# Two passes with weights by type: 16 whole chunks and a pair of half chunks in place of 18 whole chunks

**Profiler page.** How to read it: one execution, slowest core, us unless ns; L and a number is a source line. 1 busy time by engine, 2 the same in 40 slices (tenths; PEclk the granted TensorE clock), 3 DMA queues, 4 the chain that set the end, 5 groups by cost and what they waited for, 6 DMA issues and landing times.

```text
span 2443.2 us, 51787 instructions
## 1 busy us (share of the span) xinstructions
PE 2355.5 (96%) x18964; PEld 1544.5 (63%) x18965; DVE 1180.6 (48%) x2340; ACT 1082.1 (44%) x2082; POOL 293.1 (12%) x466
## 2 busy tenths in 40 slices
PE   6999999998999799999999999999999999989998
PEld 2444688885877544444444888888544444458886
DVE  5553355446889543333332445445444444444443
ACT  3553355443666443333332444433344454446662
POOL 0000000002333000000000111110000000004565
PEclk9999999999999899999999999999999999989997
DMA  3330011102333231121110233342111111012334
GB/s 122 104 103 35 27 53 52 34 18 55 88 95 84 58 129 60 37 72 47 43 43 35 92 116 112 116 145 76 61 52 35 34 34 34 34 52 80 104 98 119
DMA packets 165285, 170.63 MB, mean 70 GB/s; under 512 B 98932, under 2 KB 143348, under 8 KB 156164
## 3 DMA queue, kind: packets, MB, share of 16 engines
q1 hardware_dynamic: 139300, 80.87, 11.3%
q0 software_dynamic: 20720, 72.47, 8.8%
q10 hardware_dynamic: 5104, 15.12, 2.0%
HBM read 107.57 MB, written 51.38 MB: 65 GB/s over the span
## 4 chain that ended last, share of the span: by engine, by line
PE 86%; SPq 4%; ACT 4%; issue 2%; DVE 2%; DMA 2%; POOL 1%; POOLq 0%; DVEq 0%; ACTq 0%
PE ps L731 32%; PE ps L748 25%; PE ps L995 14%; PE ps L1114 4%; PE ps L1126 4%; PE ps L984 3%; SPq L500 2%; SPq L499 2%; DMA arena<-in_x 1%; ACT arena L1300 1%; ACT misc L1301 1%; PE ps L1150 1%; PE ps L1009 1%; SPq L580 1%; PE ps L823 0%
## 5 line engine op out<-in xcount | busy, mean ns | idle before, releaser
L731 PE MATMUL ps<-xh,arena 128*128 (+1 forms) x5376 | 909.1, 312 | 18.2 <-DVE xh L1538 10.3
L748 PE MATMUL ps<-misc,arena 128*128 128x256 f16 (+1 forms) x4128 | 726.0, 312 | 9.1 <-DVE misc L1701 6.0
L731 PEld LDWEIGHTS ps<-xh,arena 128*128 (+1 forms) x5376 | 527.5, 98 | 290.4 <-issue 25.5
L748 PEld LDWEIGHTS ps<-misc,arena 128*128 (+1 forms) x4128 | 401.8, 98 | 224.0 <-issue 7.0
L1705 DVE SCALAR_TENSOR_TENSOR misc<-ps,misc 128x256 f16<-128x256 f32 (+1 forms) x480 | 254.9, 531 | 494.0 <-ACT misc L1227 492.2
L1227 ACT ACTIVATE misc<-ps 128x256 f16<-128x256 f32 (+1 forms) x480 | 225.0, 469 | 527.1 <-PE ps L731 527.1
L995 PE MATMUL ps<-arena 128*128 128x512 f16 x1536 | 337.2, 379 | 0.0
L995 PEld LDWEIGHTS ps<-arena 128*128 128x128 f16 x1536 | 148.0, 98 | 172.9
L1952 DVE TENSOR_TENSOR arena<-misc,arena 128x512 f16<-128x512 f32 x128 | 88.6, 692 | 229.0 <-ACT arena L1361 229.0
L1699 DVE TENSOR_TENSOR arena<-ps,misc 128x256 f32<-128x256 f32 (+1 forms) x208 | 105.2, 506 | 144.0 <-ACT misc L1223 143.0
L1223 ACT ACTIVATE misc<-ps 128x256 f32<-128x256 f32 (+1 forms) x208 | 93.5, 449 | 162.4 <-PE ps L731 162.3
(11 more groups left out here) (248 smaller groups left out, 2136.0 us busy)
## 6 DMA issues: line engine op xcount, KB each, us to landing
wstage<-in_m_w POOLq DMA_DIRECT2D x16, 1024.0 KB, 5.7
parts_d<-misc POOLq DMA_DIRECT2D x64, 256.0 KB, 2.5
arena<-src_d SPq DMA_DIRECT2D x64, 256.0 KB, 3.8
src_d<-misc SPq DMA_DIRECT2D x24, 512.0 KB, 3.1
arena<-parts_d ACTq DMA_DIRECT2D x12, 1024.0 KB, 7.9
wstage<-in_c_wi POOLq DMA_DIRECT2D x6, 1024.0 KB, 5.5
wstage<-in_r_w POOLq DMA_DIRECT2D x5, 1024.0 KB, 5.5
cexp_d<-misc SPq DMA_DIRECT2D x18, 256.0 KB, 2.5
```

Source lines behind the costliest of these rows:

```text
L731: last = mm(ps[:, bank, col:col + p.n], weight(off, half, g, wp, k * F + f * 128), xh[:, xp, k, ds(start, p.n)], start=(k == 0 and n == 0) ...
L748: last = mm(ps[:, 4 + 2 * half + m, 0:p.n], weight(place[0], half, 2 if p.gated else 1, wp, f * D + m * 128), hid[:, st % 4, hp, 0:p.n], s ...
```

**Timings so far.**

- median of 3 runs: 2444.25 us (2439.24 to 2452.64)
- profiled execution: 2444.82 us, span 2443.2 us
- TensorE busy: 2355.5 us, 96% of the span
- VectorE, ScalarE, GpSimd busy: 48%, 44%, 12%
- granted TensorE clock, mean: 0.986
- share of the chain that ended last: PE 86%, SyncE's queue 4%, ACT 4%, DVE 2%

**Reference program.**

```python
# stage "ce": gated feed-forward, one set of weights per type
expert_out = (gelu(x @ Wi0[type]) * (x @ Wi1[type])) @ Wo[type]         # 256 -> 1024 -> 256
# a shared gated pass, a gate from the first token, attention, residual
...
# stage "ee": two experts per type, a and b = a + 1
out_a = relu(x @ expert_wi[type]) @ expert_wo[type]
out_b = relu(x @ expert_wi[type + 1]) @ expert_wo[type + 1]
expert_out = out_a * wa + out_b * wb
# three shared passes, a gate, a router, eight experts with capacity
...
```

**Patch.**

`ce` and `ee` run over 16 whole chunks and then a pair: two half chunks of 128 columns (two positions), each with its own start and weights, side by side in one step. Each matmul of the pair has 128 columns in place of 256, and there is one set for each half. The positions are ordered anew: of each type the sequences that fill whole chunks come first, and the left-over ones (one or two of a type) follow at the end. This takes more VectorE operations before the order (`tbl` with `T_PERM`) is known. The tables of starts and offsets are made later, as `chunk_tables`, in a step of the first pass; the waits on `tables` are gone. The pair's output is scaled, copied into `gate_in` and stored in two halves, the second store after the first has landed. In `ee` the last whole chunks are written out in place of a loop.

```diff
-NCH = (B + TYPES * (GB - 1)) // GB
+NFULL = B // GB
+CP = CH // 2
...
-        ce = FfnPass("ce", NCH // 2, CH, True, True, False, C_EXP, 9, cexp_d, 0)
+        ce = FfnPass("ce", NFULL // 2 + 1, CH, True, True, False, C_EXP, 9, cexp_d, 0)
...
-        ee = FfnPass("ee", NCH, CH, False, True, True, E_EXP, 24, src_d[0], 0)
+        ee = FfnPass("ee", NFULL + 1, CH, False, True, True, E_EXP, 24, src_d[0], 0)
...
                 if not fresh:
                     sp.wait_ge(s["x_lo"], g * 2 + (u - 1))
-                    sp.wait_ge(s["tables"], 1)
...
+                def pair_store():
+
+                    for h in range(2):
+                        first = sp.value_load(tbl[0:1, T_POS + NFULL + h:T_POS + NFULL + h + 1], min_val=0, max_val=B) * S
+                        if h == 0:
+                            sp.wait_ge(p.feat_done, p.nfeat)
+                        else:
+                            sp.wait_ge(p.st, 16 * (NFULL + 1))
+                        sp.dma_start(p.out_d[:, :, ds(first, CP)], outb[:, :, h * CP:(h + 1) * CP]).then_inc(p.st, 16)
...
                 if p is cs:
-                    pe.wait_ge(s["tables"], 1)
+                    pe.wait_ge(s["perm"], 1)
...
+                def pair_place():
+
+                    return [(pe.value_load(tbl[0:1, c + T_START:c + T_START + 1], min_val=0, max_val=NT),
+                             pe.value_load(tbl[0:1, c + at_off:c + at_off + 1], min_val=0, max_val=6 * SLOT))
+                            for c in (NFULL, NFULL + 1)
+                            for at_off in ((T_OFFE if p.two_experts else T_OFFC),)]
+
+                def parts(place):
+
+                    if isinstance(place, list):
+                        return [(off, start, h * CP, CP) for h, (start, off) in enumerate(place)]
+                    return [(*place, 0, p.n)]
...
-                        for k in range(KC):
-                            for n, (wp, xp) in enumerate(SPLIT):
-                                last = mm(ps[:, bank, col:col + p.n], weight(off, half, g, wp, k * F + f * 128),
-                                          xh[:, xp, k, ds(start, p.n)],
-                                          start=(k == 0 and n == 0), stop=(k == KC - 1 and n == 2))
+                        for off, start, c0, width in parts(place):
+                            for k in range(KC):
+                                for n, (wp, xp) in enumerate(SPLIT):
+                                    last = mm(ps[:, bank, col + c0:col + c0 + width], weight(off, half, g, wp, k * F + f * 128),
+                                              xh[:, xp, k, ds(start, width)],
+                                              start=(k == 0 and n == 0), stop=(k == KC - 1 and n == 2))
...
-                        for n, (wp, hp) in enumerate(SPLIT):
-                            last = mm(ps[:, 4 + 2 * half + m, 0:p.n],
-                                      weight(place[0], half, 2 if p.gated else 1, wp, f * D + m * 128),
-                                      hid[:, st % 4, hp, 0:p.n], start=(f == 0 and n == 0),
-                                      stop=(f == FC - 1 and n == 2))
+                        for off, _start, c0, width in parts(place):
+                            for n, (wp, hp) in enumerate(SPLIT):
+                                last = mm(ps[:, 4 + 2 * half + m, c0:c0 + width],
+                                          weight(off, half, 2 if p.gated else 1, wp, f * D + m * 128),
+                                          hid[:, st % 4, hp, c0:c0 + width], start=(f == 0 and n == 0 and c0 == 0),
+                                          stop=(f == FC - 1 and n == 2), skip_group_check=width < p.n)
...
-                    with pe.Fori(GATE_AT + 2, p.iters - 1) as i:
+                    for i in range(GATE_AT + 2, NFULL - 1):
                         body(i, False)
+                    body(NFULL, True, pair=body(NFULL - 1, False, to_pair=True))
+                elif p is ce:
+                    with pe.Fori(1, NFULL // 2 - 1) as i:
+                        body(i, False)
+                    body(NFULL // 2, True, pair=body(NFULL // 2 - 1, False, to_pair=True))
...
-            v.tensor_copy(starts[:, 1:2], cnt[:, 0:1])
-            link(v.tensor_tensor(starts[:, 2:3], cnt[:, 0:1], cnt[:, 1:2], ALU.add))
-            link(v.tensor_tensor(tmp3[0:B, :], ps[0:B, 1, 0:TYPES], starts[0:B, :], ALU.add))
+            lt = scr[:, 0:3 * 16].rearrange("p (t j) -> p t j", t=TYPES)
+            link(v.tensor_tensor(lt, scr[:, 64:80].unsqueeze(1).to_broadcast([128, TYPES, 16]),
+                                 cnt.unsqueeze(2).to_broadcast([128, TYPES, 16]), ALU.is_lt))
+            link(v.reduce_sum(whole, lt, AX.X))
+            link(v.scalar_tensor_tensor(rest, whole, -float(GB), cnt, ALU.mult, ALU.add))
+            v.tensor_scalar(part, rest, 1.0, None, ALU.is_ge)
+            link(v.tensor_scalar(extra, rest, 3.0, None, ALU.is_ge))
+            link(v.tensor_tensor(part, part, extra, ALU.subtract))
+
+            link(v.tensor_tensor(all_part, col(part, 0), col(part, 1), ALU.mult))
+            link(v.tensor_tensor(all_part, all_part, col(part, 2), ALU.mult))
+            v.tensor_tensor(col(part, 0), col(part, 0), all_part, ALU.subtract)
+            link(v.tensor_tensor(col(extra, 0), col(extra, 0), all_part, ALU.add))
+            v.tensor_tensor(nchunks, whole, extra, ALU.add)
+            link(v.tensor_tensor(left, rest, part, ALU.mult))
+            link(v.tensor_tensor(cap, cnt, left, ALU.subtract))
+            v.tensor_copy(starts[:, 1:2], col(cap, 0))
+            link(v.tensor_tensor(starts[:, 2:3], col(cap, 0), col(cap, 1), ALU.add))
+            link(v.tensor_tensor(total, starts[:, 2:3], col(cap, 2), ALU.add))
+            v.tensor_copy(col(left_at, 0), total)
+            link(v.tensor_tensor(col(left_at, 1), total, col(left, 0), ALU.add))
+            link(v.tensor_tensor(col(left_at, 2), col(left_at, 1), col(left, 1), ALU.add))
+            link(v.tensor_tensor(jump, left_at, cap, ALU.subtract))
+            link(v.tensor_tensor(jump, jump, starts, ALU.subtract))
+
+            link(v.tensor_tensor(tmp3[0:B, :], ps[0:B, 1, 0:TYPES], cap[0:B, :], ALU.is_ge))
+            link(v.tensor_tensor(tmp3[0:B, :], tmp3[0:B, :], jump[0:B, :], ALU.mult))
+            link(v.tensor_tensor(tmp3[0:B, :], tmp3[0:B, :], starts[0:B, :], ALU.add))
+            link(v.tensor_tensor(tmp3[0:B, :], tmp3[0:B, :], ps[0:B, 1, 0:TYPES], ALU.add))
             link(v.tensor_tensor(tmp3[0:B, :], tmp3[0:B, :], type_oh, ALU.mult))
...
+                    if p.dynamic and i == p.iters - 1:
+                        for h in range(2):
+                            b0 = dve.value_load(tbl[0:1, T_POS + NFULL + h:T_POS + NFULL + h + 1], min_val=0, max_val=B)
+                            last = v.tensor_copy(gate_in[:, p.feat, :, ds(b0, nb // 2)], outb[:, :, h * CP:(h + 1) * CP:S])
+                            if h == 0:
+                                link(last)
+                        last.then_inc(p.feat_done, 1)
+                        return
...
-                        if p is cs and i == 0 and 2 <= st < 6:
-                            (pair_weights, identities, masks, bias_scale)[st - 2]()
+                        if p is cs and i == 0 and 2 <= st < 7:
+                            (chunk_tables, pair_weights, identities, masks, bias_scale)[st - 2]()
```

More of the change, by code:

```diff
@@ L244, in build @@
             "iotas", "dve", "small_in", "bias_in", "order_oh", "order_mm", "soft_sub", "soft_exp",
-            "tables", "perm", "consts",
+            "perm", "consts",
             "w_first_in0", "w_first_in1", "w_first_in2", "w_first_hi", "w_first_lo", "w_in0", "w_in1", "w_hi", "w_ready", "x_half", "x_in0", "x_in1", "x_hi", "x_lo",
@@ L284, in __init__ @@
                 self.nst = iters if two_experts else 2 * (self.i0 + iters)
+                self.last_steps = 16
+                if dynamic and not two_experts:
+                    self.last_steps, self.nl2, self.nev, self.nst = FC, self.nl2 - 1, self.nev - 1, self.nst - 1
+                self.nfeat = self.nst
+                if dynamic:
+                    self.nst += 1
             def bank(self, st, gate):
@@ L337, in build @@
         loads += [(a["e_swi"][1], E_SHARE[1][0], SW, None), (a["e_swo"][1], E_SHARE[1][1], SW, None)]
-        loads += [(a["e_swi"][2], E_SHARE[2][0], SW, (ce.l2, 2 * ce.iters)), (a["e_swo"][2], E_SHARE[2][1], SW, None)]
+        loads += [(a["e_swi"][2], E_SHARE[2][0], SW, (ce.l2, ce.nl2)), (a["e_swo"][2], E_SHARE[2][1], SW, None)]
         for e in range(E2):
@@ L546, in stores @@
                     z_load(0, 1)
-                    with sp.Fori(GATE_AT, p.iters) as i:
+                    with sp.Fori(GATE_AT, NFULL) as i:
                         store(i, 0, i)
+                    pair_store()
+                elif p is ce:
+                    with sp.Fori(0, NFULL // 2) as i:
+                        store(i, 0, i * 2)
```

(101 more changed lines are left out.)

**Forecast.** TensorE was taken to set the pace where the change acts. Savings of 12.1 + 17.2 = 29.3 us less 5.1 us of costs gave -24 us, so 2420 us, range 2411 to 2446.

**Outcome.** The edit hardly moved the run time (-0.25%).

The changed kernel takes 2440.69 us, the kernel before 2447.3 us (medians of 20 runs each), a ratio of 0.9975 with an interval of 0.9964 to 0.9986: faster by 6.1 us (3.4 to 8.8), where 24 were forecast. The executions of one kernel scatter by some 8 us either way with the granted clock of TensorE (its mean over the execution, as a share of full speed): in 20 executions of the changed kernel the clock was 0.981 to 0.989, and the time 2448.5 to 2433.0.

What follows compares the result with a forecast made beforehand.

Steps and rivals of the forecast that it cites:

- the sign of every term: Whole kernel: savings of 12.1 us in `ce` and 17.2 in `ee`, against 5.1 us of added costs.
- the price of a half-width product: In the pairs of `ce` and `ee`: 65 ns for each 128-column product, so 18.7 and 25.0 us for the pairs.
- The rival that the forecast named: In the pairs: register operations and loads run serially, 107 ns a half-width product, about 2449 us; slower given 0.12.
- The later start: At the start: some 17 more linked VectorE operations cost about 3 us, tables made later in the shared pass 1.5 us.
- The tail of `ce`: At the end of `ce`: the second value load and feature copy cost some 0.6 us.

**Why the prediction was wrong.**

**What held.** TensorE sets the pace in both passes with weights by type (`ce` and `ee`), and in each of them two whole chunks are exchanged for one pair of half chunks. The change is faster, 2440.69 us against 2447.3, and the sign of every term was right.

**The step that failed: the price of a half-width product.** The prediction took 57 ns for a product of 128 columns from a stage with fixed addresses (its two rows, 0.45 us apart, give 59), saw register operations of 46 ns ahead of the loads, and put 65 ns for both. With fixed addresses the 57 is right (55.8 measured); the 8 ns put on top for the register operations are what failed. The pair runs at 85 to 90 ns a product once it is under way. So `ce` gains 7.6 us in place of 12.1, and `ee` 41.9 - 33.4 = 8.5 us by its steps (32 whole-chunk steps of 1.31 us against 16 steps of the pair of 2.09 us) in place of 17.2. Together that is 13 of the 18 us by which the forecast (24 us saved) was off.

**The cause: register operations on TensorE's path of instructions.** The weights' place depends on the type, so two of three products need an address worked out first. With the same products and loads and the addresses written as constants a product takes 55.8 ns, and the kernel 2413.84 us (ratio to the kernel before 0.9864, where the change alone has 0.9975); with a third register operation for three products it takes about 130 ns, and the kernel 2471.08 us (ratio 1.0097), slower than with 18 whole chunks. In both kernels that have them this is 130 ns for one register operation. At 256 columns three products last 3 x 109 = 328 ns, and two operations at 130 ns, 260 ns, fit behind them; at 128 columns three products last 167 ns, and the operations show. The error of method: the 46 ns in the record were taken for the price, and the pace of the whole chunks could not show the real one, since it lies below what their columns take.

**The rival that the forecast named** was that operations and loads run one after the other until a half costs a whole, 107 ns. Half of the mechanism was right: the register operations do set the pace, but the loads do not add to it. The 87 ns lie between the two prices.

**Weight loads are not the limit.** The Trainium skill, in TensorE: Matmul & The Clock Gate, section Back-to-back issue gap, gives some 81 ns for a product of 128 columns in a sustained stream of loads and products. That is near the 87 ns measured here, but with constant addresses 384 such products of the pair in `ee`, each with its own load, ran at 55.8 ns, so this trace disagrees. It agrees with the 56 ns that the same section of the Trainium skill gives for an isolated product, with no load counted.

**The later start: 4.5 us forecast, 7.8 in the trace.** The first product comes 3.9 us later (forecast 3), because the chain of VectorE operations ahead of the order is 4.0 us longer: it has 29 operations between the counts and the order in place of 7, so 22 more at 0.18 us, where the forecast counted 17. The rest, 3.8 us (forecast 1.5), comes in the next steps of the first pass: the output weights are ready later (VectorE finishes them at 29.4 us in place of 24.7), VectorE makes tables and pair weights while TensorE waits for its hidden values (2.73 us idle ahead of step 4 in place of 1.49), and the granted clock fell to 0.69 between 31.5 and 37.0 us. With the start alone undone (the numbers of the order written as constants) the changed kernel takes 2431.91 us (ratio 0.9943, against 0.9975 with it): 7.8 us. Adding the start alone to the kernel before gave ratios of 1.000 and 1.0026 in two sets of runs, while both traces showed 7.3 and 8.1 us; so its size in the time is known to a few us only.

**The tail of `ce`: 0.6 us forecast for the second value load and feature copy, 2.5 in the trace,** of which about 1 is that read and copy (TensorE stands still for 2.5 us there in place of 1.5). With both table reads moved ahead of the wait for the pair's output the stretch was 0.9 us shorter, in one execution, and the clock was low there all the same (0.74; 0.58 in the changed kernel, 1.00 in the kernel before).

**The sum.** -7.6 - 8.5 + 7.8 + 2.5 = -5.8 us by these terms; -6.1 us (3.4 to 8.8) by the ratio. That they meet so closely is in part luck: some 1.5 us of the 2.5 is the clock of one execution, and stretches that the change does not touch differ between the two traces by 0.6 to 6.9 us.

**What to carry to other kernels.**

Before narrow products replace wide ones, count the register operations per product on TensorE: work that is hidden behind 256 columns can set the pace at 128, and the duration in its record need not be its price. Take the pace of a narrow product from a stream with the same kind of addresses, or measure it. And a chain of linked small operations ahead of the first loads was paid in full at the start here (4.0 us more of chain, the first product 3.9 us later), so it belongs in the sum with its count times the measured distance, and what it pushes into later steps is to be added.

**What the runs showed of the hardware.**

- In a stream of 128-column products a register operation ahead of a weight load costs TensorE about 130 ns (87 ns a product at two for three products, 130 at three for three), while its record shows 46 ns. When a pair begins, its first sets of products still run at 67 to 80 ns; why is not shown.
- 128-column float16 products with a weight load of 128x128 each run at 55.8 ns over a whole pair of 384 when their addresses are fixed.
- The granted clock of the same instructions differs between executions: in the gate's stretch it was 1.00 (2.4 GHz) after TensorE had paused for 1.5 us in the kernel before, and 0.54 (mostly the lower level, 1.2 GHz) after 1.6 us in the same kernel with more operations at the start, and the clock of whole executions went from 0.981 to 0.989 with 15 us between their times.
